# Moving the casts of shared blocks 2 and 3, and reordering DVE's routing, in a one-core attention and mixture-of-experts kernel

## The chip, the core and the metric

The kernel runs on one core of one Trainium2 chip. The metric is device time in microseconds (us), the median of several executions. Its engines are named as in the profile: PE (TensorE, matmuls), PEld (its weight loads), DVE (VectorE), ACT (ScalarE), POOL (GpSimd) and SP (SyncE, which here only issues DMAs).

## What is computed

One layer over x (4 batches of 128 tokens, 512 features): a cross-attention to 2048 context rows per batch, a causal self-attention with 16 heads and compressed queries and keys, and a mixture of experts. The change lies in the last part:

```python
x2 = layernorm(x).reshape(512, 512)
scores = sigmoid(x2 @ gate_w.T)                 # 16 experts
topk_idx, topk_w = ...                          # 4 experts of the best 2 of 4 groups, weights normed, x 2.5
routed = sum_e combine[:, e] * (relu(x2 @ up_w[e].T)**2 @ down_w[e].T)
shared = relu(x2 @ shared_up.T)**2 @ shared_down.T      # inner width 1024
x = x + routed + shared
```

## The kernel before

Every engine has its own program, written out by hand in the order in which it runs; semaphores (`wait_ge`, `then_inc`) tie them. An engine that waits holds back all that stands behind the wait.

Matmuls that need float32 accuracy are split in three: both operands have a high part, a cast made by ACT (`..._hi`), and a low part, what the cast left, a subtraction made by DVE or POOL (`..._lo`).

The shared expert is cut into four blocks of inner width 256. Blocks 0 and 1 are worked on early, in halves of 256 tokens (`up_half`, `first_down`, `down_half`, `relu_half`, `squared_half`, `gated_half`). Blocks 2 and 3 (`FIRST` is 2) come later over all 512 tokens (`up`, `down`, `squares`, `gated`). Their raw weights land in `raw`; `up_hi` and `down_hi` cast them on ACT into `u_w` and `d_w`, `up_lo` and `down_lo` make block 2's low parts on DVE, and POOL makes the low part of block 3's `u_w` in one instruction.

The last normalised rows of each batch (`normalise`, on DVE, writes `xn`; POOL's `last_rows` gives the inverse root and stores the rows) are transposed by PE (`rows_T`), cast (`rows_hi`, ACT), split (`rows_lo`, DVE, writes `xT_l`), and go to the router: `router` and `logits` on PE with `router_copy` and `router_exp` on ACT. With the fourth batch's exponential DVE begins the routing, a chain of short dependent instructions:

- `routing` ranks the experts and ends with `r_sel`, the selection;
- PE's `counts`, in the midst of `up(2)`, counts tokens per expert (`cnt_mm`);
- `weights` makes the weights of the chosen experts (to `cw_h`, `cw_l`);
- `rows_of_groups` makes each chosen entry's position from the counts (`r_more` to `group4`) and from it the tables `in_row` and `in_group` (`ent_ok`);
- PE's `entries` multiplies these tables (`ent_mm`);
- `slot_experts` says which expert each slot of 32 rows belongs to;
- `group_entries` reads the product and writes `from_row` and `to_row` (`idx_ok`).

POOL then gathers the rows of the first groups by an indirect DMA (`gather_rows`, into `xs`), PE transposes them (`group_rows_T`, L2071) within `down(2)` and the loop over 20 groups of 128 rows begins with `group_up` (L2102). SP loads the 16 routed experts' weights (`load_routed`, 1 MB each) as places come free; the loads of experts 5, 9 and 14 wait for the end of `down_half(1)`, those of 7, 13 and 15 stand behind a wait for `idx_ok`.

Of the kernel before, what the change touches and what calls it, by code (L numbers as in the profile page):

```python
# [25 lines left out]
P = 128  # L26
# [10 lines left out]
def layer_program(nc, x, ctx_in, ctxT_in, wqT, wkT, wv, wd, wu, woT, experts, bq, bk, bv, gate, bias_e,  # L37
# [41 lines left out]
    with ExitStack() as es:  # L79
# [388 lines left out]
        def _(sp):  # L468
# [84 lines left out]
            sp.wait_ge(acc_mm, FIRST)  # L553
            for e in (5, 9, 14):
                load_routed(e)
            sp.wait_ge(idx_ok, 1)
            load_routed(7)
            sp.wait_ge(up_mm, IC * NSH)
            load_routed(13)
# [18 lines left out]
        def _(pool):  # L578
# [97 lines left out]
            for u in range(13, 16):  # L676
                unit_weights(u)
            last_rows(2)
            last_rows(3)

            pool.wait_ge(o_mm, G)
# [7 lines left out]
            pool.wait_ge(u_hi, NSH)  # L689
            nc.gpsimd.tensor_tensor(u_part(NSH - 1, 1), raw[:, 1, 0:HALF], f32(u_part(NSH - 1, 0)), ALU.subtract).then_inc(u_lo_pool, 1)  # L690

            def gather_rows(s):
                if s >= NXS:
# [42 lines left out]
        def _(act_e):  # L736
# [235 lines left out]
            unit_exp(14)  # L972
            unit_copy(12)
            unit_exp(15)
            for u in range(13, 16):
                unit_copy(u)
            relu_half(0, 0)
            attended_hi(3)
            squared_half(0, 0)
# [2 lines left out]
            relu_half(1, 0)  # L982
            router_exp(2)
            squared_half(1, 0)
            for e in range(FIRST, NSH):
                up_hi(e)
                if e < NSH - 1:
                    down_hi(e)
            rows_hi(norm_no["last", 3], 3, bank[rows_bank(3)])
            router_copy(3)  # L990
            router_exp(3)
# [40 lines left out]
            def copy_up(g):  # L1032
                n = up_no(g, NQ - 1)
                if g == GS:
                    act_e.wait_ge(up_mm, IC * NSH)
                    act_e.wait_ge(acc_mm, NSH - 1)
                    for i in range(GS):
                        act_e.wait_ge(wx_in[i], 16 * NQ)
                third[g] = third_of(g)
                place_free(n)  # L1040
                copy(copies[n % NC][:], WX[:, bass.ds(third[g] * (2 * HALF), HALF)]).then_inc(up_third, 1)  # L1041
# [27 lines left out]
        def _(dve):  # L1069
# [100 lines left out]
            def routing():  # L1170
# [19 lines left out]
                V_.tensor_scalar(flat(r_sel), flat(r_rank), float(TOP_K), None, ALU.is_lt).then_inc(sel_ok, 1)  # L1190
                dve.wait_ge(sel_ok, 1)

            def weights():

                dve.wait_ge(u_lo_pool, 1)
# [4 lines left out]
                V_.scalar_tensor_tensor(out=r_cw[:], in0=r_w[:], scalar=ROUTED_SCALE, in1=r_sum[:].unsqueeze(2).to_broadcast([P, NB, NE]),  # L1200
                                        op0=ALU.mult, op1=ALU.mult)
                link(V_.tensor_tensor(r_is[:], flat(r_rank).unsqueeze(1).to_broadcast([P, TOP_K, NB * NE]),
                                      place_no[:].unsqueeze(2).to_broadcast([P, TOP_K, NB * NE]), ALU.is_equal))
# [9 lines left out]
            def rows_of_groups():  # L1213


                counts = bank[B_A][:, NB * NE:NB * NE + NE]
                dve.wait_ge(cnt_mm, 1)
                dve.wait_ge(numbers, 2)
                link(V_.tensor_tensor(r_more[:], counts.unsqueeze(2).to_broadcast([P, NE, MORE]),
                                      filled[:].unsqueeze(1).to_broadcast([P, NE, MORE]), ALU.is_gt))  # L1220
# [16 lines left out]
                link(V_.tensor_tensor(group4[:], pos4[:], row4[:], ALU.subtract))  # L1237
                V_.tensor_tensor(in_row[:], row_no[:].unsqueeze(1).to_broadcast([P, NK, P]),
                                 row4[:].unsqueeze(2).to_broadcast([P, NK, P]), ALU.is_equal)
                link(V_.tensor_tensor(r_eq[:], group_row[:].unsqueeze(1).to_broadcast([P, NK, NG]),  # L1240
                                      group4[:].unsqueeze(2).to_broadcast([P, NK, NG]), ALU.is_equal))
                V_.tensor_tensor(in_group[:, :, 0:NG], r_eq[:], entry_no[:].rearrange("p k b -> p (k b)").unsqueeze(2).to_broadcast([P, NK, NG]), ALU.mult)
                V_.tensor_tensor(in_group[:, :, NG:2 * NG], r_eq[:], f32(cw_h[:]).unsqueeze(2).to_broadcast([P, NK, NG]), ALU.mult)
                V_.tensor_tensor(in_group[:, :, 2 * NG:3 * NG], r_eq[:], f32(cw_l[:]).unsqueeze(2).to_broadcast([P, NK, NG]),
                                 ALU.mult).then_inc(ent_ok, 1)

            def slot_experts():
# [2 lines left out]
                link(V_.tensor_tensor(r_ended[:], row_no[:, 0:ND].unsqueeze(2).to_broadcast([P, ND, NE]),  # L1250
                                      r_end[:].unsqueeze(1).to_broadcast([P, ND, NE]), ALU.is_ge))
                link(V_.tensor_reduce(out=s_exp[:], in_=r_ended[:], op=ALU.add, axis=AX.X))
                link(V_.tensor_scalar(slot_expert[:], s_exp[:], float(NE - 1), None, ALU.min))

            def group_entries():

# [235 lines left out]
            attended_lo(2)  # L1492
            inverse_sums(14)
            inverse_sums(15)
            self_added(2)
            moments(l2, 2)
            normalise(l2, 2)
            attended_lo(3)
            rows_lo(l2, 2, bank[rows_bank(2)])
            gated_half(0, 0)  # L1500
            self_added(3)
            moments(l3, 3)
            gated_half(1, 0)
            normalise(l3, 3)
            up_lo(FIRST)
            rows_lo(l3, 3, bank[rows_bank(3)])
            down_lo(FIRST)
            dve.wait_ge(d_lo, 1)

            routing()  # L1510
            gated_half(0, 1)
            weights()
            gated_half(1, 1)
            rows_of_groups()
            gated(FIRST)
            slot_experts()
            group_entries()

# [101 lines left out]
        def _(pe):  # L1620
# [96 lines left out]
                            between()  # L1717
                    last.then_inc(up_mm, 1)

            def down_tile(e, b, first=False, final=False):  # L1720
                for m in range(IC):
                    o = m * D
                    last = split_mm(bank[B_ACC[b]][:], (inner(gh, gh2, e, m)[:, tok(b)], inner(gl, gl2, e, m)[:, tok(b)]),
                                    (d_part(e, 0)[:, o:o + D], d_part(e, 1)[:, o:o + D]), first and m == 0, final and m == IC - 1)
# [8 lines left out]
                    last = down_tile(e, b, final=final)  # L1733
                last.then_inc(acc_mm, 1)

            def up_half(e, h, m, between=None):

                pe.wait_ge(ulo_first, 2 * e + 2)
                for c in range(DC):
# [4 lines left out]
                    if between is not None and c == 1:  # L1744
                        between()
                if m == IC - 1:
                    last.then_inc(up_mm, 1)

# [11 lines left out]
                pe.wait_ge(exp_ok, UNITS - 2)  # L1760
                up_half(e, 0, m)

            def first_down(e, b):
# [6 lines left out]
                down_tile(e, b, first=e == 0)  # L1770

            def pair_scores(u):

# [241 lines left out]
            first_down(0, 0)  # L2015
            rows_T(norm_no["last", 3], bank[rows_bank(3)])
            first_down(1, 1)
            first_down(1, 0)
            router(3)

            for e in range(FIRST):
                pe.wait_ge(relu_ok, FIRST)
                for m in range(IC):
                    up_half(e, 1, m, (lambda: logits(3)) if e == m == 0 else None)
            pe.wait_ge(rexp_ok, NB)

            def down_half(e):
# [34 lines left out]
            def group_rows_T(g):  # L2062
# [1 line left out]
                if g == 0:  # L2064
                    pe.wait_ge(relu_ok, IC * FIRST + 2)
                elif g == 1:
                    pe.wait_ge(idx_ok, 1)
                else:
                    pe.wait_ge(xsT_ok, g - 1)
                for c in range(DC):  # L2070
# [160 lines left out]
```

## Time and profile before

| | us |
|---|---|
| median of 3 runs | 354.42 (354.0 to 355.52) |
| the profiled execution's own time | 356.54 |
| its span in the trace | 354.8 |
| busy: PE / DVE / ACT / POOL | 331.3 / 240.7 / 191.0 / 97.7 |

The profile is one execution, whose own time lies 2.1 us over the median. Busy shares are means over stages; what counts for the change is the stretch from about 190 to 250 us, in which shared blocks are worked on by PE while DVE makes the routing, before the loop over groups.

### The profile page before, as it was taken

How to read it: one execution, taken by the hardware profiler on the slowest of the kernel's cores; microseconds unless marked ns; L12 is line 12 of the kernel's file. 1: busy time of each engine (PE TensorE's matmuls, PEld its weight loads, DVE VectorE, ACT ScalarE, POOL GpSimd, SP SyncE). 2: the span in 40 equal slices, each digit the busy share in tenths (PEclk: the TensorE clock that was granted, in tenths of full speed). 3: DMA queues.
4: the chain of work that ended last, by engine and by line, in shares of the span. 5: the costliest groups of instructions: out<-in, count | busy, mean ns of one | idle time of the engine just before them, and what ended most of it. 6: DMA issues, size and time to landing. Idle time of an engine off the chain costs nothing.

```text
span 354.8 us, 6991 instructions
## 1 busy us (share of the span) xinstructions
PE 331.3 (93%) x2522; PEld 231.8 (65%) x2522; DVE 240.7 (68%) x480; ACT 191.0 (54%) x432; POOL 97.7 (28%) x114
## 2 busy tenths in 40 slices
PE   6999989999999998997899899897999999999995
PEld 4988756677777756766689778685544444444453
DVE  2885789655589547749885469970546777778586
ACT  2366765525566476466776453311146777777510
POOL 3600400000001311217583150014346755522000
PEclk9999999999999999999999999998999999999999
DMA  6984499975422229026041463699635643421483
GB/s 230 395 328 177 173 374 412 414 258 196 157 92 90 91 90 325 2 101 285 2 151 61 158 258 127 240 402 393 232 96 176 212 150 121 134 101 61 145 330 119
DMA packets 17185, 69.70 MB, mean 196 GB/s; under 512 B 2816, under 2 KB 3328, under 8 KB 14592
## 3 DMA queue, kind: packets, MB, share of 16 engines
q1 hardware_dynamic: 12768, 56.93, 42.6%
q0 software_dynamic: 3520, 11.54, 9.6%
q10 hardware_dynamic: 864, 0.79, 0.7%
q8 instruction: 21, 0.34, 0.4%
q14 instruction: 12, 0.10, 0.1%
HBM read 61.91 MB, written 7.34 MB: 195 GB/s over the span
## 4 chain that ended last, share of the span: by engine, by line
PE 66%; DVE 18%; ACT 7%; issue 4%; DMA 4%; DVEq 0%; POOL 0%; ACTq 0%; POOLq 0%
PE bank L2102 10%; PE bank L2134 10%; PE bank L1953 8%; PE bank L1625 6%; PE bank L1627 6%; PE bank L1626 6%; PE bank L2071 3%; DVE res L1602 2%; DMA xs<-x_rows,from_row 2%; PE bank L1837 2%; DMA raw<-in_wkT 2%; PE bank L1897 2%; PE bank L1794 2%; DVE cT L1313 1%; PE bank L1784 1%
## 5 line engine op out<-in xcount | busy, mean ns | idle before, releaser
L1953 PE MATMUL bank<-ring,wT 128*128 128x384 f32 x128 | 44.0, 487 | 0.7 <-ACT wT L907 0.7
L2102 PE MATMUL bank<-WX,xsT 128*32 128x256 f32 (+1 forms) x256 | 36.4, 380 | 0.0
L695 POOL DMA_INDIRECT xs<-x_rows,from_row x20 | 21.9, 1094 | 52.7 <-DVE to_row L1267 26.1
L2134 PE MATMUL bank<-WX,hsT 128*32 128x512 f32 (+1 forms) x128 | 36.2, 595 | 0.0
L1313 DVE TENSOR_TENSOR cT<-ring_T,cT 128x512 fp32r<-128x512 f32 x45 | 30.0, 709 | 6.5 <-ACT cT L759 6.5
L1953 PEld LDWEIGHTS bank<-ring,wT 128*128 128x128 f32 x128 | 23.6, 190 | 14.2 <-ACT wT L907 0.9
L759 ACT CAST cT<-ring_T 128x512 fp32r<-128x512 f32 x48 | 27.0, 618 | 4.6 <-PE bank L1627 4.5
L2102 PEld LDWEIGHTS bank<-WX,xsT 128*32 128x32 f32 x256 | 17.1, 110 | 18.9 <-issue 8.3
L1549 DVE COPY copy<-WX 128x1024 f32 x32 | 21.3, 709 | 11.8 <-PE bank L2134 6.8
L2102 PE MATMUL bank<-copy,xsT 128*32 128x256 f32 x384 | 29.3, 380 | 0.0
L2134 PE MATMUL bank<-copy,hsT 128*32 128x512 f32 x192 | 29.1, 595 | 0.0
L605 POOL TENSOR_TENSOR rstd<-var,mhalf 128x1 f32<-128x1 f32 x12 | 7.4, 617 | 73.2 <-DVE var L1095 73.2
L1525 DVE COPY xsT<-bank 128x512 f32<-128x512 f32 x20 | 13.1, 685 | 18.0 <-PE bank L2071 18.0
L1556 DVE COPY copy<-WX 128x1024 f32 x32 | 21.3, 709 | 5.7 <-PE bank L2102 4.0
L702 POOL DMA_INDIRECT y_rows<-ys,to_row x16 | 18.3, 1145 | 12.8 <-ACT ys L1017 10.4
L2134 PEld LDWEIGHTS bank<-WX,hsT 128*32 128x32 f32 x128 | 8.2, 109 | 20.2 <-issue 19.9
L1041 ACT COPY copy<-WX 128x1024 f32 x16 | 16.8, 1048 | 8.4 <-PE bank L2134 7.2
L1625 PE MATMUL bank<-cT,qk_h 128*128 128x512 f32 x48 | 20.0, 417 | 0.2 <-POOL cT L623 0.2
L1627 PE MATMUL bank<-cT,qk_l 128*128 128x512 f32 x48 | 18.9, 393 | 0.0
L1626 PE MATMUL bank<-cT,qk_h 128*128 128x512 f32 x48 | 18.8, 391 | 0.0
L1004 ACT ACTIVATE hs<-bank 128x256 f32<-128x256 f32 x20 | 7.7, 386 | 19.5 <-PE bank L2102 19.2
L1625 PE MATMUL bank<-xT_l,u_w 128*128 128x256 f32 (+2 forms) x56 | 18.0, 322 | 0.0
(302 smaller groups left out, 884.6 us busy)
## 6 DMA issues: line engine op xcount, KB each, us to landing
WX<-in_experts SPq DMA_DIRECT2D x16, 1024.0 KB, 6.4
ring_T<-in_ctxT SPq DMA_DIRECT2D x16, 768.0 KB, 7.4
ring<-in_ctx SPq DMA_DIRECT2D x16, 768.0 KB, 5.0
WX<-y_rows SPq DMA_DIRECT2D x4, 1024.0 KB, 9.3
raw<-in_experts SPq DMA_DIRECT2D x3, 1024.0 KB, 4.8
raw<-in_wqT SPq DMA_DIRECT2D x4, 256.0 KB, 5.8
res<-in_x SPq DMA_DIRECT2D x4, 256.0 KB, 8.0
raw<-in_woT SPq DMA_DIRECT2D x1, 1024.0 KB, 5.1
```

The lines of the kernel that those rows point to most:

```text
L695: nc.gpsimd.indirect_dma_start(out=xs[:, s % NXS, :], out_offset=None, in_=x_rows, in_offset=bass.IndirectOffsetOnAxis(ap=from_row[:, s:s ...
L702: nc.gpsimd.indirect_dma_start(out=y_rows, out_offset=bass.IndirectOffsetOnAxis(ap=to_row[:, s:s + 1], axis=0), in_=ys[:, s % NYS, :], in_ ...
L759: copy(cT[:, g % 2, 0, t, :], ring_T[:, g % RING_T, t, :]).then_inc(cThi_ok, 1)
L1313: V_.tensor_tensor(cT[:, g % 2, 1, t, :], ring_T[:, g % RING_T, t, :], f32(cT[:, g % 2, 0, t, :]), ALU.subtract).then_inc(cTlo_ok, 1)
L1549: V_.tensor_copy(copies[n % NC][:], WX[:, bass.ds(middle[g][q - 1] * (2 * HALF), HALF)]).then_inc(up_copied, 1)
L1556: V_.tensor_copy(copies[n % NC][:], WX[:, bass.ds(values[q - 1] * (2 * HALF) + HALF, HALF)]).then_inc(down_copied, 1)
L1625: mm(dst, a[0], b[1], start=start, stop=False)
L1626: mm(dst, a[0], b[0], start=False, stop=False)
L1627: return mm(dst, a[1], b[0], start=False, stop=stop)
L1953: last = mm(bank[B_O][:, 0:TD], wT[:, g % 2, k * P:(k + 1) * P], ring[:, g % RING, k, :], start=(c == 0 and k == 0), stop=(c == NCH - 1 an ...
L2102: last = mm(bank[B_H[g % 2]][q * SLOT:(q + 1) * SLOT, 0:IC * P], xsT[:, g % 2, c * P + q * SLOT:c * P + (q + 1) * SLOT], w, start=c == 0, ...
L2134: last = mm(bank[B_Y[g % 2]][q * SLOT:(q + 1) * SLOT, :], hsT[:, g % 2, m * P + q * SLOT:m * P + (q + 1) * SLOT], w, start=m == 0, stop=m ...
```

## The change

1. ACT: `up_hi(2)`, `up_hi(3)` and `down_hi(2)`, 128x1024 each, move from behind `squared_half(1, 0)` to places between the copies of the last attention units.
2. DVE: `up_lo(2)` moves ahead of `self_added(2)` and `down_lo(2)` behind `normalise(l2, 2)`; `normalise(l3, 3)` now stands ahead of `gated_half(1, 0)`. The wait for `d_lo` falls away.
3. POOL: block 3's low part moves from behind the index constants to between `last_rows(2)` and `last_rows(3)`.
4. DVE: `rows_of_groups` is cut in two: `positions` (to `group4`) now comes ahead of `weights`, the rest stays behind it. The comparison `r_is`, which both use, becomes `places`, right behind `routing`. `gated_half(1, 1)` stands between `positions` and `weights`.
5. DVE: `slot_experts` moves behind `group_entries` and raises `idx_ok` to 2. PE's second `group_rows_T`, ACT's first `copy_up` and SP's load of expert 7 now wait for 2; POOL's gathers still wait for 1.
6. PE: `router(3)` moves ahead of `first_down(1, 0)`, and `logits(3)` into the middle of it.

```diff
@@ sync
-            sp.wait_ge(idx_ok, 1)
+            sp.wait_ge(idx_ok, 2)
             load_routed(7)
@@ scalar
-            for u in range(13, 16):
-                unit_copy(u)
+            unit_copy(13)
+            up_hi(FIRST)
+            up_hi(FIRST + 1)
+            unit_copy(14)
+            down_hi(FIRST)
+            unit_copy(15)
             relu_half(0, 0)
...
             squared_half(1, 0)
-            for e in range(FIRST, NSH):
-                up_hi(e)
-                if e < NSH - 1:
-                    down_hi(e)
             rows_hi(norm_no["last", 3], 3, bank[rows_bank(3)])
@@ vector
-                link(V_.tensor_scalar(slot_expert[:], s_exp[:], float(NE - 1), None, ALU.min))
+                V_.tensor_scalar(slot_expert[:], s_exp[:], float(NE - 1), None, ALU.min).then_inc(idx_ok, 1)
+                dve.wait_ge(idx_ok, 2)
...
             routing()
+            places()
             gated_half(0, 1)
+            positions()
+            gated_half(1, 1)
             weights()
-            gated_half(1, 1)
             rows_of_groups()
             gated(FIRST)
+            group_entries()
             slot_experts()
-            group_entries()
@@ tensor
             first_down(1, 1)
-            first_down(1, 0)
             router(3)
+            first_down(1, 0, lambda: logits(3))
```

How the instructions stand, first on DVE between the moments of batch 3 and the start of the routing. `gl` is a `gated_half`, `xn` a `normalise`, `u_w` is `up_lo(2)`, `d_w` `down_lo(2)`, `xT_l` `rows_lo`, and `r_g` and `r_c` are the first rows of `routing`. Before:

```order
L1095 TENSOR_SCALAR var<-mv 128x1
L1149 TENSOR_TENSOR gl<-act,gh 128x2x256
L1105 TENSOR_SCALAR xn<-res,mv,rstd 128x512
L1085 TENSOR_TENSOR u_w_74<-raw,u_w_74 128x1024
L1110 TENSOR_TENSOR xT_l<-bank,xT_h 128x4x128
L1089 TENSOR_TENSOR d_w_78<-raw,d_w_78 128x1024
L1174 MEMSET r_g 128x16
L1174 MEMSET r_c 128x64
```

In the changed kernel, at the same place:

```order
L1095 TENSOR_SCALAR var<-mv 128x1
L1105 TENSOR_SCALAR xn<-res,mv,rstd 128x512
L1149 TENSOR_TENSOR gl<-act,gh 128x2x256
L1110 TENSOR_TENSOR xT_l<-bank,xT_h 128x4x128
L1174 MEMSET r_g 128x16
L1174 MEMSET r_c 128x64
```

The two subtractions of 128x1024 are gone from here, and `xn` no longer stands behind `gl`. The second place is DVE in the changed kernel between the last two softmax units (`hrd`) and the low part of batch 3's attention (`aT_last`), where they now stand, around the residual (`res`) and moments of batch 2:

```order
L1138 RECIPROCAL hrd<-hden 128x4 x2
L1085 TENSOR_TENSOR u_w_74<-raw,u_w_74 128x1024
L1368 TENSOR_TENSOR res<-bank,res 128x512
L1093 BN_STATS stats<-res 128x6
L1094 BN_AGGR mv<-stats 128x2
L1095 TENSOR_SCALAR var<-mv 128x1
L1105 TENSOR_SCALAR xn<-res,mv,rstd 128x512
L1089 TENSOR_TENSOR d_w_78<-raw,d_w_78 128x1024
L1358 TENSOR_TENSOR aT_last<-bank,aT_last 128x512
```

Before, `res` followed directly on `hrd` and `aT_last` on `xn`. The third place is DVE at the end of the routing: `r_end` to `slot_expert` are `slot_experts`, `s_ent` to `s_token` are `group_entries`, and POOL's gathers are let go by `to_row`. Before:

```order
L1145 TENSOR_TENSOR gl_83<-act,gh_82 128x512 x2
L1249 TENSOR_TENSOR r_end<-r_base,r_nt 128x16
L1250 TENSOR_TENSOR r_ended<-row_no,r_end 128x1024
L1252 TENSOR_REDUCE s_exp<-r_ended 128x64
L1253 TENSOR_SCALAR slot_expert<-s_exp 128x64
L1259 COPY s_ent<-bank 128x20
```

In the changed kernel, from `to_row` on:

```order
L1275 SCALAR_TENSOR_TENSOR to_row<-s_ent,s_free 128x20
L1278 CAST s_row<-from_row 128x4
L1279 TENSOR_TENSOR s_token<-s_token,s_row 128x4
L1256 TENSOR_TENSOR r_end<-r_base,r_nt 128x16
L1257 TENSOR_TENSOR r_ended<-row_no,r_end 128x1024
L1259 TENSOR_REDUCE s_exp<-r_ended 128x64
L1260 TENSOR_SCALAR slot_expert<-s_exp 128x64
L1534 COPY xsT<-bank 128x512 x2
```

The four rows of `slot_experts` now stand behind `to_row`, ahead of the first use of the gathered rows (`xsT`).

## Rows read from the trace of the kernel before

**Rows 1.** The page: span, and the clock granted to PE in 40 slices, in tenths.
```profile
span 354.8 us, 6991 instructions
...
PEclk9999999999999999999999999998999999999999
```
**Rows 2.** Timeline of PE: start us, us, engine, line, operation, count, [idle before <-releaser].
```profile
207.42 0.66 PE L1632 MATMUL bank<-ident,xn 128*128 128x128 f32 x4 [0.51 <-DVE xn L1105]
...
219.11 0.30 PE L2039 MATMUL bank<-r_sel,upper 128*128 128x64 f32 x1 [0.20 <-DVE r_sel L1190]
...
219.57 0.59 PE L2043 MATMUL bank<-r_sel,ones 128*128 128x16 f32 x4
...
226.03 0.50 PE L1625 MATMUL bank<-d_w,gh 128*128 128x512 f32 x1 [1.55 <-DVE r_pos L1231]
...
231.84 1.97 PE L2051 MATMUL bank<-in_group,in_row 128*128 128x60 f32 x16
...
245.96 1.11 PE L2071 MATMUL bank<-ident,xs 128*128 128x128 f32 x4 [2.24 <-DMA xs<-x_rows,from_row]
...
249.90 3.66 PE L2102 MATMUL bank<-WX,xsT 128*32 128x256 f32 x64
```
**Rows 3.** Stretch behind the gather: length, busy by engine, granted clock, DMA share, GB/s.
```profile
246.00:249.30 3.30, 3.30 (x10) 2.74 (x11) 0.69 (x1) 0.00 (x0) 0.95 (x1) 0.50 0.86 351
```
**Rows 4.** Chain that ended last, from the selection to the gather: start us, us.
```profile
218.86 0.20 DVE r_sel L1190
...
219.09 0.69 DVE gl L1149
...
220.85 0.34 DVE r_is L1202
...
223.16 0.41 DVE r_more L1219
...
231.39 0.40 DVE in_group L1244
...
232.99 0.10 DVE r_end L1249
...
235.63 0.21 DVE slot_expert L1253
...
237.81 8.10 DMA xs<-x_rows,from_row
```
**Rows 5.** Timeline of DVE ahead of the routing.
```profile
207.28 1.22 DVE L1085 TENSOR_TENSOR u_w<-raw,u_w 128x1024 fp32r<-128x1024 f32 x1
209.53 0.69 DVE L1110 TENSOR_TENSOR xT_l<-bank,xT_h 128x512 fp32r<-128x512 f32 x1 [1.03 <-ACT xT_h L752]
210.13 2.65 DVE L1089 TENSOR_TENSOR d_w<-raw,d_w 128x1024 fp32r<-128x1024 f32 x1
```
**Rows 6.** Timeline of POOL, the same stretch.
```profile
204.64 0.56 POOL L605 TENSOR_TENSOR rstd<-var,mhalf 128x1 f32<-128x1 f32 x1 [7.11 <-DVE var L1095]
...
209.28 2.41 POOL L690 TENSOR_TENSOR u_w<-raw,u_w 128x1024 fp32r<-128x1024 f32 x1
```
**Rows 7.** Timeline of ACT.
```profile
193.95 0.59 ACT L848 COPY hwT_last<-bank 128x512 f32<-128x512 f32 x1 [2.46 <-PE bank L1794]
195.82 0.59 ACT L848 COPY hwT_odd<-bank 128x512 f32<-128x512 f32 x1 [1.27 <-PE bank L1794]
...
206.08 1.04 ACT L745 CAST u_w<-raw 128x1024 fp32r<-128x1024 f32 x1
...
208.91 0.58 ACT L752 CAST xT_h<-bank 128x512 fp32r<-128x512 f32 x1
...
212.42 0.18 ACT L891 ACTIVATE r_exp<-bank 128x16 f32<-128x16 f32 x1 [0.82 <-PE bank L1884]
```
**Rows 8.** Source line of the gathers, all 20.
```profile
DMA to landing us min/median/max: 3.4/3.7/9.0
```
**Rows 9.** DMA issues between 239 and 240 us: KB each, us to landing.
```profile
WX<-in_experts SPq DMA_DIRECT2D x1, 1024.0 KB, 9.8
```

More of the change, by code:

```diff
@@ L678, in _ @@
             last_rows(2)
+            pool.wait_ge(u_hi, NSH)
+            nc.gpsimd.tensor_tensor(u_part(NSH - 1, 1), raw[:, 1, 0:HALF], f32(u_part(NSH - 1, 0)), ALU.subtract).then_inc(u_lo_pool, 1)
             last_rows(3)
@@ L1038, in copy_up @@
                         act_e.wait_ge(wx_in[i], 16 * NQ)
+                if g == GS:
+                    act_e.wait_ge(idx_ok, 2)
                 third[g] = third_of(g)
@@ L1191, in routing, with places @@
                 dve.wait_ge(sel_ok, 1)
+            def places():
+                link(V_.tensor_tensor(r_is[:], flat(r_rank).unsqueeze(1).to_broadcast([P, TOP_K, NB * NE]),
+                                      place_no[:].unsqueeze(2).to_broadcast([P, TOP_K, NB * NE]), ALU.is_equal))
             def weights():
-                dve.wait_ge(u_lo_pool, 1)
                 link(V_.tensor_tensor(flat(r_w), f32(flat(r_sel)), flat(r_sco), ALU.mult))
@@ L1200, in weights @@
                 V_.scalar_tensor_tensor(out=r_cw[:], in0=r_w[:], scalar=ROUTED_SCALE, in1=r_sum[:].unsqueeze(2).to_broadcast([P, NB, NE]),
-                                        op0=ALU.mult, op1=ALU.mult)
-                link(V_.tensor_tensor(r_is[:], flat(r_rank).unsqueeze(1).to_broadcast([P, TOP_K, NB * NE]),
-                                      place_no[:].unsqueeze(2).to_broadcast([P, TOP_K, NB * NE]), ALU.is_equal))
+                                        op0=ALU.mult, op1=ALU.mult).then_inc(cnt_ok, 1)
+                dve.wait_ge(cnt_ok, 2)
                 by_place(cw4, r_cw)
@@ L1211, in by_place, with positions @@
                 link(V_.tensor_reduce(out=dst[:], in_=r_at[:].rearrange("p k (b e) -> p (k b) e", b=NB), op=ALU.add, axis=AX.X))
-            def rows_of_groups():
+            def positions():
                 counts = bank[B_A][:, NB * NE:NB * NE + NE]
@@ L1218, in rows_of_groups @@
                 dve.wait_ge(numbers, 2)
+                dve.wait_ge(u_lo_pool, 1)
                 link(V_.tensor_tensor(r_more[:], counts.unsqueeze(2).to_broadcast([P, NE, MORE]),
@@ L1237, in rows_of_groups @@
                 link(V_.tensor_tensor(group4[:], pos4[:], row4[:], ALU.subtract))
+            def rows_of_groups():
                 V_.tensor_tensor(in_row[:], row_no[:].unsqueeze(1).to_broadcast([P, NK, P]),
@@ L1494, in _ @@
             inverse_sums(15)
+            up_lo(FIRST)
             self_added(2)
@@ L1497, in _ @@
             normalise(l2, 2)
+            down_lo(FIRST)
             attended_lo(3)
@@ L1502, in _ @@
             moments(l3, 3)
+            normalise(l3, 3)
             gated_half(1, 0)
-            normalise(l3, 3)
-            up_lo(FIRST)
             rows_lo(l3, 3, bank[rows_bank(3)])
-            down_lo(FIRST)
-            dve.wait_ge(d_lo, 1)
             routing()
+            places()
             gated_half(0, 1)
+            positions()
+            gated_half(1, 1)
             weights()
-            gated_half(1, 1)
             rows_of_groups()
             gated(FIRST)
+            group_entries()
             slot_experts()
-            group_entries()
             def group_rows(g):
@@ L1718, in up, with down_tile @@
                     last.then_inc(up_mm, 1)
-            def down_tile(e, b, first=False, final=False):
+            def down_tile(e, b, first=False, final=False, between=None):
                 for m in range(IC):
+                    if m and between is not None:
+                        between()
                     o = m * D
@@ L1734, in down, with up_half @@
                 last.then_inc(acc_mm, 1)
-            def up_half(e, h, m, between=None):
+            def up_half(e, h, m):
                 pe.wait_ge(ulo_first, 2 * e + 2)
@@ L1743, in up_half @@
                                     (xT_h[:, c, half(h)], xT_l[:, c, half(h)]), c == 0, c == DC - 1)
-                    if between is not None and c == 1:
-                        between()
                 if m == IC - 1:
@@ L1761, in first_up, with first_down @@
                 up_half(e, 0, m)
-            def first_down(e, b):
+            def first_down(e, b, between=None):
                 pe.wait_ge(dlo_first, 2 * e + 2)
@@ L1769, in first_down @@
                     pe.wait_ge(rexp_ok, NB - 1)
-                down_tile(e, b, first=e == 0)
+                down_tile(e, b, first=e == 0, between=between)
             def pair_scores(u):
@@ L2023, in _ @@
                 for m in range(IC):
-                    up_half(e, 1, m, (lambda: logits(3)) if e == m == 0 else None)
+                    up_half(e, 1, m)
             pe.wait_ge(rexp_ok, NB)
@@ L2066, in group_rows_T @@
                 elif g == 1:
-                    pe.wait_ge(idx_ok, 1)
+                    pe.wait_ge(idx_ok, 2)
                 else:
```

2 lines of the change are left out of this document (removed).

## The prediction

> **What bounds the kernel now.** I read the page first, for the span and the clock [rows 1]. PE is busy nearly all the time, and its clock is at full speed in all slices but one, so time is lost where PE waits or runs slow. Then I read PE's timeline around the change [rows 2]. The reader is to see three waits between 204 and 250 us: 0.51 us for the fourth batch's normalised rows (`xn`) at 207.42, 1.55 us for `r_pos` at 226.03, and 2.24 us for the first gathered rows at 245.96. The selection costs only 0.20 us at 219.11. The last wait costs twice: in the 3.30 us behind it the granted clock is 0.50, the lower level of 1.2 GHz [rows 3], so PE did there what takes 1.65 us at full clock. The other two waits were not followed by a lower clock, as the only slow slice is the one near 245 us [rows 1]. Next I followed the chain that ended last [rows 4]. It is DVE without a pause from the selection to `in_group`, then `gl` and `slot_experts`, then `group_entries`, POOL's issue, and 8.10 us of gather. Last I read DVE, POOL and ACT ahead of the routing [rows 5 to 7], to see what the moved casts cost where they are and what room there is where they go.
>
> **The casts at their new places.** On ACT, `up_hi(2)` and `up_hi(3)` take about 1.04 us each and fall into an idle stretch of 2.46 us, `down_hi(2)` into one of 1.27 us [rows 7]. ACT waited for PE there, so I cost them at nothing; were the raw weights late, the copies behind them would be late by as much. On DVE, `up_lo(2)` takes 1.22 us [rows 5] right behind the last `hrd`, where DVE has nothing else until PE's projection; I cost it at 0 to 0.2 us of delay for `res`, which has slack before PE wants its rows. `down_lo(2)` should take 1.22 us as well, the same shape. In the kernel before it took 2.65 us: POOL's low part of `u_w`, also 128x1024, ran from 209.28 to 211.69, and `down_lo` ended at 212.78, 1.09 us after it [rows 5, 6]. So DVE stood still for 1.43 us. `rows_lo`, which reads PSUM, took its 0.69 us in the midst of POOL's instruction and was not held [rows 5]. The Trainium skill (SBUF — State Buffer, Who interferes with whom) has the rule: DVE's second SBUF port pair is shared with GpSimd under an exclusive lock, and whoever comes second waits for the whole instruction. The trace agrees, with 1.43 us lost. By that rule moving POOL's instruction up is no gain by itself: it may hold DVE at the new place. POOL was idle for 7.11 us up to 204.64, that is from 197.53, just after it stored the rows of batch 2 [rows 6]; DVE's `down_lo(2)` follows the same `xn` without such a store ahead of it, so it comes first and POOL, which nobody waits for there, comes second. Cost 0; the other outcome is a rival below. POOL's 2.41 us end long before it has to make the next inverse root at 204.64.
>
> **The way to the selection.** `xn` of batch 3 no longer waits for ACT's squares: its inverse root was there at 205.20 [rows 6], so `rows_T` loses its wait and starts at about 206.9 instead of 207.42. It takes 0.66 us [rows 2]; ACT, now free, casts at 207.6 instead of 208.91 [rows 7], and `rows_lo` follows 0.62 us later as before, from 208.2 to 208.9 (before to 210.22) [rows 5]. From there to the end of the exponential it took 2.38 us before (to 212.60 [rows 7]); with the router ahead of `first_down(1, 0)` at most that, so it ends at 210.8 to 211.3. DVE started the routing at 212.78, when `down_lo` let it go, and ended `r_sel` at 219.06 [rows 4, 5], 6.28 us. So the selection is there at about 217.3.
>
> **The counts.** PE got to `counts` at 218.91 without the wait, 11.5 us after `rows_T`; with `rows_T` at 206.9 it gets there at 218.4, which is later than the selection. The end of `counts` is 1.05 us further on (219.57 and 0.59, less 219.11 [rows 2]), at 219.5. DVE has only `places` (0.34) and one `gated_half` (0.69) to do from 217.3 [rows 4], so it now stands idle for a good 1 us: a third of the work taken off the chain ahead of the routing turns into a new wait for PE.
>
> **From the counts to the entries.** Between the selection (219.06) and the end of `in_group` (231.79) DVE ran 12.73 us without a pause [rows 4]. Of these `r_is` and one `gated_half` now lie ahead of the counts, and 12.73 - 0.34 - 0.69 = 11.7 us are left. So `in_group` ends at 231.2: 0.6 us earlier, for which I take 0.3 to 1.1 (the upper end if PE gets to `counts` by some tenths earlier). PE's wait at 226.03 goes: `r_pos` is done 2.87 us after `r_more` begins [rows 2, 4], at 222.4, and PE ends `up(2)` only at 223.8 (218.4 plus 5.37 from `counts` to 224.48). But what PE gains there it gives back at `entries`. `down_half` takes 5.6 to 5.8 us (226.03 to 231.84), to 229.5, and PE then waits about 1.7 us for `in_group`. So moving `positions` ahead of `weights` buys PE nothing by itself.
>
> **From the entries to the gather.** `entries` start at 231.25 and take 1.97 us, to 233.2; `gl` is done by then (1.20 us from 231.2). `slot_experts`, 2.85 us (232.99 to 235.84), no longer stands before `group_entries`, and from 235.84 to the gather's issue it was 1.97 us [rows 2, 4]. So the gather is issued at 235.2 instead of 237.81. PE wants the rows when `up(3)` and three tiles of `down(2)` are done: before, from 231.84 to 245.96 less 2.24, 11.9 us [rows 2]; now at 243.1. With the 8.10 us of before the rows land at 243.3; with the median of all gathers, 3.7, at 238.9; with the longest, 9.0, at 244.2 [rows 8]. Load 7, which was issued ahead of the gather, now comes about 2 us behind it, so I take some 6 us: hidden, and the 2.24 us wait is gone, and with it the half clock.
>
> **The sum.** 0.6 (entries earlier) + 2.24 (gather hidden) + 1.65 (clock kept) = 4.5 us. `group_up` starts at 245.4 instead of 249.90 [rows 2], and behind it the loop over groups is the same work: expert 15's weights and the copies are let go by PE's own progress. Against the profiled 356.54 us that is 352.0. That execution lies 2.1 us over the median. If the timed ones lost the clock as it did, the median of 354.42 goes to 349.9; if they did not (their spread of 1.5 us would fit), only 2.85 us are to be had, and it goes to 351.6. I take 351.0.
>
> **Rivals.**
> *The new wait costs the clock.* PE now waits about 1.7 us at `entries`, between the 1.55 us that kept the full clock and the 2.24 us that lost it [rows 1 to 3]. If it loses it, 3.3 us at half speed cost 1.65 us: 352.6, on the edge of what can be told from no change. Near to the 1.55, so 20%.
> *The gather stays late.* It lands after 9.0 us, or POOL's issue is held by `slot_experts`, now beside it, for as much as `down_lo` was held, 1.43 us: with 8.10 us that is 244.7, 1.6 us late, and 352.6 at most. Against it speaks that load 7 is out of the way. 7%.
> *POOL comes first at the lock.* By the rule of the SBUF page `down_lo(2)` would then stand still for up to 2.41 us [rows 6], `aT_last` behind it, and PE's last projection: 351.0 + 2.2 = 353.2. It takes a `down_lo` that is 0.9 us later than I reckon. 8%.
> *Slower: late weights.* Load 7 now waits for `slot_experts`, to about 237.4, and 13 and 15 stand behind it on SP's queue. `group_up` of the second group needs it at about 247.2 (half of 3.66 us behind 245.4 [rows 2]). The longest of those loads took 9.8 us [rows 9], to 247.2, just in time. Each further us is a us lost; slower than now by 0.5% needs a landing 5 us later, 14.8 us after its issue, which nothing in the trace reaches. 5%.
>
> **How the numbers follow.** 0.5% of the median is 1.8 us, about what a measurement of this kernel tells from no change: faster is below 352.65, slower above 356.2. The forecast (60%) is faster; of the two rivals at 352.6 most counts as faster with the other terms' spread, 20 of 27; the lock rival is same. So faster 0.80, same 0.15, slower 0.05. The range reaches from 349.2 (all timed executions lost the clock, and 1.1 instead of 0.6 us at the entries) to 353.2 (lock).
>
> **What would show it.** In the changed profile: `down_lo(2)` at 1.2 us and POOL's low part behind it; `rows_T` without a wait; DVE idle for about 1 us before `r_more`; no wait of PE before `down_half`, one of 1.5 to 2 us before `entries`; the gather issued 2.6 us earlier and not waited for; full clock up to `group_up`. A wait of PE at L2071 or at L2102, or a clock of 0.50 behind `entries`, would make it wrong.

## The result and the profile after

The changed kernel took 353.65 us in the median (350.51 to 354.66, 15 runs), the kernel before beside it 354.24 us (353.13 to 355.67, 15 runs): a ratio of 0.9955 [0.9933, 0.9977], 0.45% less. The forecast was 351.0 us, in a range from 349.2 to 353.2. The 15 times lie in two heaps: seven from 350.51 to 352.38, eight from 353.65 to 354.66. The median is the lowest of the upper heap, so that the medians alone differ by only 0.17%. The profiled execution, 353.81 us, is of the upper one. One execution of the kernel before, of 840.51 us beside a later experiment, does not enter the ratios.

The page of the changed kernel, span and granted clock:

```profile
span 352.1 us, 6990 instructions
...
PEclk9899999999999999999999999969999999999999
```

The dent near 245 us [rows 1] has gone, and a deeper one stands in the slice ahead of it, from 229 to 238 us. PE's timeline shows what is there (columns as in [rows 2]); the first row, the last output projection, is an anchor behind which all kernels here have the same work up to the routing:

```profile
199.09 0.47 PE L1634 MATMUL bank<-wo_w,aT_last 128*128 128x512 f32 x1 [0.89 <-issue]
...
206.14 0.60 PE L1641 MATMUL bank<-ident,xn 128*128 128x128 f32 x4
...
217.70 0.19 PE L2048 MATMUL bank<-r_sel,upper 128*128 128x64 f32 x1
...
222.81 0.40 PE L1634 MATMUL bank<-d_w,gh 128*128 128x512 f32 x1
...
230.53 3.22 PE L2060 MATMUL bank<-in_group,in_row 128*128 128x60 f32 x16 [2.10 <-DVE in_group L1251]
...
245.38 0.60 PE L2080 MATMUL bank<-ident,xs 128*128 128x128 f32 x4
...
247.74 3.66 PE L2111 MATMUL bank<-WX,xsT 128*32 128x256 f32 x64
```

The four waits of [rows 2] are gone: none at `rows_T` (206.14), at `counts` (217.70), ahead of `down_half` (222.81) or at the gathered rows (245.38). One is new, 2.10 us ahead of the entries, and the entries take 3.22 us instead of 1.97. The clock in the stretches before, at and behind them (columns as in [rows 3]):

```profile
226.00:230.90 4.90, 2.79 (x15) 2.06 (x13) 4.77 (x8) 0.00 (x0) 0.00 (x0) 1.00 1.00 371
230.90:234.30 3.40, 3.40 (x17) 3.30 (x17) 1.26 (x6) 0.00 (x0) 0.00 (x0) 0.51 1.02 422
234.30:237.60 3.30, 3.30 (x10) 2.53 (x9) 3.10 (x10) 0.00 (x0) 1.85 (x1) 0.50 0.97 410
237.60:241.00 3.40, 3.40 (x16) 2.77 (x15) 0.51 (x2) 1.23 (x2) 2.50 (x3) 0.97 0.69 219
```

For 6.7 us the granted clock is 0.50, the lower level of 1.2 GHz; PE did there what takes 3.35 us at the full one. The kernel before had 3.3 us of it, behind the gather [rows 3].

DVE, at the low parts' new place, ahead of `r_more`, and in `slot_experts`:

```profile
196.03 1.22 DVE L1089 TENSOR_TENSOR d_w<-raw,d_w 128x1024 fp32r<-128x1024 f32 x1
...
218.69 0.41 DVE L1223 TENSOR_TENSOR r_more<-bank,filled 128x240 f32<-128x240 f32 x1 [1.24 <-PE bank L2052]
...
235.44 1.23 DVE L1257 TENSOR_TENSOR r_ended<-row_no,r_end 128x1024 f32<-128x1024 f32 x1
```

POOL, its low part and the first gather:

```profile
197.04 2.43 POOL L680 TENSOR_TENSOR u_w<-raw,u_w 128x1024 fp32r<-128x1024 f32 x1
...
235.74 1.85 POOL L693 DMA_INDIRECT xs<-x_rows,from_row  x1 [28.50 <-DVE to_row L1275]
```

`down_lo(2)` takes 1.22 us instead of 2.65 [rows 5], and POOL comes second. DVE stands idle 1.24 us for the counts.

Executions start unevenly: PE reached the anchor at 199.68 us in the first profile of the kernel before and at 198.84 in a second, at 199.09 here. So traces are compared below by the distance from the anchor to `group_up`, where everything around the change has been paid for or not; from there to the end of the span they all take 104.1 to 105.0 us. A profile is one execution, and not always a typical one: that of "weights first" is the slowest of its six (350.95 us), those of "+ 8 matmuls", "casts only" and "slot experts last only" are the fastest of theirs (350.98, 351.34 and 351.83 us), and that of "positions only" lies 1.4 us under its median. The last four columns are of the profiles.

| kernel | timed median, us (runs) | ratio to before [95%] | anchor to `group_up` | PE's wait at the entries | at clock 0.50, behind the anchor | PE's wait for gathered rows |
|---|---|---|---|---|---|---|
| before, two profiles | 354.24 to 354.55 | 1 | 50.22, 49.56 | 0 | 3.3, some 3.4 | 2.24, 2.21 |
| changed, two profiles | 353.65 (15) | 0.9955 [0.9933, 0.9977] | 48.65, 47.02 | 2.10, 2.09 | 6.7, 3.4 | 0 |
| + 8 matmuls in the wait | 351.25 (6) | 0.9908 [0.9882, 0.9935] | 45.49 | 0.22 | 0 | 0 |
| + 3 matmuls in the wait | 351.51 (8) | 0.9927 [0.9903, 0.9951] | 45.51 | 1.39 | 0 | 0 |
| entries inside `up(3)` | 351.30 (6) | 0.9898 [0.9870, 0.9926] | 45.61 | 0.68 | 0 | 1.30 |
| weights first | 349.88 (6) | 0.9859 [0.9832, 0.9887] | 45.03 | 0 | 0 | 0.74 |
| casts only | 352.11 (7) | 0.9928 [0.9902, 0.9953] | 46.20 | 0 | 0 | 1.62 |
| slot experts last only | 352.34 (6) | 0.9943 [0.9923, 0.9964] | 47.20 | 0 | 0 | 0.5 |
| positions only | 353.96 (12) | 0.9985 [0.9966, 1.0005] | 47.88 | 2.05 | 3.4 | 0 |
| casts and positions | 353.73 (12) | 0.9965 [0.9938, 0.9991] | 48.65 | 2.09 | 6.8 | 0 |
| before + 8 matmuls at the gather | 354.19 (12) | 0.9991 [0.9978, 1.0005] | 49.16 | 0 | 0 | 0.52 |
| weights first, load 14 later | 349.56 (4) | 0.9862 [0.9837, 0.9887] | 44.02 | 0 | 0 | 0 |

### The profile page after: what moved, and what is told of

It reads as the page before. It is cut to its first block, busy times and chain, and to the rows that moved or that the text cites. A ratio compares the mean times of both kernels' runs of the same rounds, so it can differ in the third digit from the quotient of the medians.

```text
span 352.1 us, 6990 instructions
## 1 busy us (share of the span) xinstructions
PE 331.0 (94%) x2522; PEld 232.4 (66%) x2522; DVE 239.0 (68%) x480; ACT 191.0 (54%) x432; POOL 99.7 (28%) x114
## 4 chain that ended last, share of the span: by engine, by line
PE 74%; DVE 14%; ACT 6%; issue 3%; DMA 2%; DVEq 0%; POOL 0%; ACTq 0%
PE bank L2111 10%; PE bank L2143 10%; PE bank L1634 9%; PE bank L1636 8%; PE bank L1962 8%; PE bank L1635 8%; PE bank L2080 3%; DVE res L1611 2%; PE bank L1846 2%; DMA raw<-in_wkT 2%; PE bank L1906 2%; PE bank L1803 2%; DVE cT L1321 1%; PE bank L1793 1%; PE bank L2122 1%
## 5 line engine op out<-in xcount | busy, mean ns | idle before, releaser
L693 POOL DMA_INDIRECT xs<-x_rows,from_row x20 | 23.1, 1154 | 53.8 <-DVE to_row L1275 28.5
L1634 PE MATMUL bank<-xT_l,u_w 128*128 128x256 f32 (+2 forms) x56 | 18.8, 335 | 0.0
L1636 PE MATMUL bank<-xT_h,u_w 128*128 128x256 f32 (+2 forms) x56 | 18.2, 325 | 0.0
```

The lines of the kernel that those rows point to most:

```text
L693: nc.gpsimd.indirect_dma_start(out=xs[:, s % NXS, :], out_offset=None, in_=x_rows, in_offset=bass.IndirectOffsetOnAxis(ap=from_row[:, s:s ...
L1634: mm(dst, a[0], b[1], start=start, stop=False)
L1636: return mm(dst, a[1], b[0], start=False, stop=stop)
```

## The experiments

### Is it the clock? Matmuls in the new wait

Theory: the new wait itself costs nothing, as PE would have had to wait for the entries anyhow; what the change lost is the clock behind it. The rival: what it lost is elsewhere (the later gather issue, late weights), and a filled wait changes nothing.

```diff
             down_half(1)
+            for _ in range(8):
+                mm(bank[B_W][:], xT_h[:, 0, 0:P], xT_h[:, 0, :], start=True, stop=True)
             entries()
```

> The changed kernel with 8 extra matmuls (128x512, into a PSUM bank that nobody reads before up(3) starts it afresh) between down_half(1) and entries, where PE waits 2.10 us for in_group. Nothing else moves; the extra work takes about 1.9 us of that wait. Theory A (the clock: the wait lets the granted clock fall to 0.50 for 6.7 us, which costs 3.35 us): clock 1.00 behind entries, the 16 matmuls of entries in 1.8 us instead of 3.2, group_up 3.3 us earlier than in the changed kernel, median about 350.4 us, ratio to before 0.989. Theory B (what is lost is the wait itself, or the gather, and the clock record is only a sign of it): no change, about 353.6 us, ratio 0.9955.

Measured 351.25 us. PE's rows in this kernel:

```profile
228.50 2.01 PE L2069 MATMUL bank<-xT_h 128*128 128x512 f32 x8
...
230.74 1.97 PE L2060 MATMUL bank<-in_group,in_row 128*128 128x60 f32 x16 [0.22 <-DVE in_group L1251]
```

The entries start no earlier (31.43 us behind the anchor, in the changed kernel 31.44), but take 1.97 us, and `group_up` is 3.16 us nearer. Behind the wait the clock stays at full speed:

```profile
230.00:232.00 2.00, 1.78 (x15) 1.35 (x13) 1.89 (x4) 0.00 (x0) 0.00 (x0) 1.00 1.00 373
232.00:234.00 2.00, 2.00 (x13) 1.76 (x13) 1.12 (x10) 0.00 (x0) 0.00 (x0) 1.00 1.01 422
```

The programs of DVE and POOL were left as they were, so this is the clock. The median lies 0.85 us above theory A's 350.4 us: the timed executions of the changed kernel did not all lose the 3.35 us of its profile, as its second profile below shows. Three matmuls instead of eight tell the wait's length from what follows it:

> The changed kernel with three matmuls of 128x512 ahead of the entries instead of eight; their results are not read. They fill about 0.7 us of the 2.10 us wait, so some 1.4 us are left, less than the 1.55 us that kept the clock at 1.00 in the kernel before. Theory A1 (the length of the wait decides whether the clock falls): full clock up to the groups, entries 1.97 us, 351.3 us, ratio 0.991. Theory A2 (what decides is that small 60-column matmuls come behind a wait, whatever its length): 0.50 for some us behind the entries, 353.6 us, ratio 0.9955.

Measured 351.51 us; the entries and the clock behind them:

```profile
230.87 1.97 PE L2060 MATMUL bank<-in_group,in_row 128*128 128x60 f32 x16 [1.39 <-DVE in_group L1251]
```

```profile
230.80:234.20 3.40, 3.33 (x23) 3.06 (x24) 2.40 (x13) 0.00 (x0) 0.00 (x0) 1.00 0.99 417
```

With a wait of 1.39 us the clock stays, the same small matmuls behind it. Seven of the eight timed executions lie at or below 352.24 us, one at 354.65. A2 falls; A1 is borne out in this profile.

### The changed kernel and the kernel before, profiled again

> The changed kernel, a second profiled execution. Its timed ones lie in two heaps, seven from 350.5 to 352.4 us and eight from 353.6 to 354.7. Theory A (what lies between the heaps is the clock behind the new wait): a profiled execution of some 351.5 us has 1.00 behind the entries or at most 3.3 us at 0.50, one of some 354 us 6.7 us at 0.50. Theory G (the landing of the gathers makes the heaps): the clock is alike in both, and TensorE waits for the gathered rows in the slower one.

351.74 us. PE's rows, and the clock from the wait's end on:

```profile
229.86 1.97 PE L2060 MATMUL bank<-in_group,in_row 128*128 128x60 f32 x16 [2.09 <-DVE in_group L1251]
...
245.46 3.66 PE L2111 MATMUL bank<-WX,xsT 128*32 128x256 f32 x64
```

```profile
229.80:232.00 2.20, 2.14 (x17) 2.08 (x18) 1.34 (x4) 0.00 (x0) 0.00 (x0) 0.99 1.00 421
232.00:235.40 3.40, 3.40 (x10) 2.65 (x9) 3.16 (x13) 0.00 (x0) 1.58 (x1) 0.51 1.01 422
235.40:238.70 3.30, 3.30 (x16) 2.66 (x15) 0.79 (x2) 1.23 (x2) 2.39 (x4) 1.00 0.96 349
```

The same kernel and the same wait, but 3.4 us at 0.50 instead of 6.7, and `group_up` 1.63 us nearer to the anchor; half of the 3.3 us less is 1.65. Another 0.65 us is the earlier start. Neither profile waits for gathered rows, so theory A is borne out for these two executions; that the other timed ones split for this reason is likely, not shown. The mean granted clock of each of the 15 timed executions is on record: of the upper heap seven have 0.982 to 0.984 and one 0.989, of the lower heap four have 0.990 to 0.993 and three 0.984. So eleven of the 15 fit theory A; the mean takes in falls elsewhere in the kernel too, and for the other four the cause stays open.

> The kernel before, a second profiled execution. The first took 356.54 us, above every timed one (353.13 to 355.95). Theory H (its 2.24 us wait for the first gather, with the 3.3 us at 0.50 behind it, is a late landing that the timed executions don't have): some 354.4 us, the first gather lands in less than its 8.10 us, the wait is below 2 us and the clock stays at 1.00. Theory J (the wait is there in all of them): wait 2.2 us and 0.50 behind it again, whatever the time.

354.74 us, with the wait and the lower clock behind it again (gather 8.1 us):

```profile
245.07 0.66 PE L2071 MATMUL bank<-ident,xs 128*128 128x128 f32 x4 [2.21 <-DMA xs<-x_rows,from_row]
```

```profile
245.00:246.40 1.40, 1.33 (x8) 1.19 (x9) 0.57 (x1) 0.00 (x0) 0.00 (x0) 1.00 1.01 415
246.40:249.00 2.60, 2.60 (x16) 1.54 (x18) 0.62 (x2) 0.00 (x0) 1.21 (x2) 0.50 0.86 304
249.00:250.00 1.00, 1.00 (x20) 0.44 (x16) 1.00 (x3) 0.00 (x0) 0.69 (x1) 0.58 0.90 315
```

Theory J holds for the two profiles, not for all executions. Of the 53 timed ones of the kernel before that stand beside the experiments, four have a mean granted clock of 1.000, which leaves no room for 3.3 us at 0.50 (the first profile, with them, has 0.995). They took 353.34 to 353.89 us, only 0.7 to 1.1 us under the medians of their rounds. Of the 1.8 us between the two profiles, 0.84 is the later anchor.

### Which part of the change brings the wait

Undoing part 4 alone (`positions` goes back behind `weights`, and the comparison of `places` into it; casts early and slot experts last stay). The calls on DVE, without the lines that moved between the functions:

```diff
-            places()
             gated_half(0, 1)
-            positions()
-            gated_half(1, 1)
             weights()
+            gated_half(1, 1)
+            positions()
             rows_of_groups()
```

> The changed kernel with part 4 of the change undone: DVE makes weights before positions again, as in the kernel before; casts, slot experts and router stay changed. If positions ahead of weights only trades the wait of PE (theory A): weights (2.5 us) fill DVE's idle 1.24 us at the counts, in_group ends about 1.5 us earlier, PE waits some 0.3 us before down_half and 0.2 us before entries, no fall of the clock, 353.65 - 3.35 - 1.5 = 348.8 us, ratio 0.985. Theory B (positions first is what gains, since PE no longer waits 1.55 us for r_pos): slower than the changed kernel, 354 us or more, ratio 1.00.

Measured 349.88 us, the best but for a variant of it that can't be told from it. DVE around the counts:

```profile
216.76 0.20 DVE L1190 TENSOR_SCALAR r_sel<-r_rank 128x64 fp32r<-128x64 f32 x1
...
220.45 0.69 DVE L1149 TENSOR_TENSOR gl<-act,gh 128x512 fp32r<-128x512 f32 x1
221.06 0.40 DVE L1219 TENSOR_TENSOR r_more<-bank,filled 128x240 f32<-128x240 f32 x1
```

PE in the same kernel:

```profile
199.76 0.47 PE L1629 MATMUL bank<-wo_w,aT_last 128*128 128x512 f32 x1 [0.89 <-issue]
...
223.94 0.50 PE L1629 MATMUL bank<-d_w,gh 128*128 128x512 f32 x1 [0.28 <-DVE r_pos L1231]
...
229.75 1.97 PE L2055 MATMUL bank<-in_group,in_row 128*128 128x60 f32 x16
...
244.21 0.66 PE L2075 MATMUL bank<-ident,xs 128*128 128x128 f32 x4 [0.74 <-DMA xs<-x_rows,from_row]
```

The weights now fill the time in which DVE would stand idle for the counts: `r_more` has no wait, and the entries start 29.99 us behind the anchor instead of 31.44. PE's wait at the entries is gone, and there is only one of 0.28 us ahead of `down_half`. So once the casts are early, positions first is a loss. The median is 1.1 us off its expectation; in the profile, the slowest of the six executions, PE waits 0.74 us for the second gather, the next bound there.

The parts alone and in pairs say the same. "Casts only" is parts 1 to 3 and 6, the other two are one part each on the kernel before:

> The kernel before with parts 1 to 3 and 6 alone (casts, low parts, router order); weights before positions and slot experts before the group entries as before. DVE starts the routing 2.2 us earlier and never waits, so in_group and entries come 2.2 us earlier; the gather still stands behind slot_experts and load 7, lands after about 8 us, and PE still waits about 2.2 us for it, with the clock at 0.50 behind that wait: 354.24 - 2.2 = 352.0 us, ratio 0.994. Theory B (the casts are hidden anyway): 354.2 us, ratio 1.00. If the gather is shortened too: below 351.

> The kernel before with the slot experts behind the rows of the groups alone (part 5); casts and weights stay where they were. Theory A (what the change gives is the earlier first gather, what it loses is TensorE's clock at the new wait): there is no new wait here, and VectorE reaches the tokens of the entries some 2.6 us earlier (about 233.8), so the first gather is issued at about 235, the second at about 237 with some 8 us of landing; TensorE's 2.24 us wait and the stretch at 0.50 behind it are mostly gone. 351.4 us (350.6 to 352.2), ratio about 0.9915. Theory B (the order of the routing alone brings nothing, the moved casts do): 354.4 us, ratio 1.000.

> The kernel before with the positions ahead of the weights alone (part 4). Both theories: no wait ahead of down_half, a new wait of about 1.8 us ahead of the entries instead; the first gather is no earlier, since the slot experts still stand ahead of it. Theory A: the clock falls to 0.50 behind the new wait, but entries and up(3) that are slower only use up the 2.24 us wait for the gather: 353.9 to 354.8 us, ratio 0.998 to 1.001. Theory B (the clock's 3.3 us add to what stands): 357.7 us, ratio 1.009.

> The changed kernel with the slot experts ahead of the entries of the groups again (parts 1 to 4, without part 5). Theory E (positions first leave VectorE idle ahead of r_more, in_group ends some 1.4 us later than with the weights first, and TensorE's wait of about 2.1 us there costs the clock; behind that slowed work the gather's earlier issue is worth little): 353.9 us, ratio 0.999, against 0.993 for parts 1 to 3 alone. Theory F (the parts add up as they do alone, 2.3 us for the casts and 0.4 us for the positions): 351.7 us, ratio 0.9925.

Measured 352.11, 352.34, 353.96 and 353.73 us. Casts and slot experts last gain 2.3 and 2.0 us alone and 4.5 together: they add up. The first has its expected time, but not by the expected path: in its profile PE waits 1.62 us for the gather instead of 2.2, and the clock stays at 1.00 behind it. The second is 0.14 us past theory A's range and far from B (PE's wait for gathered rows fell to 0.5 us). Positions only fit theory A in time. The profile:

```profile
231.25 1.97 PE L2060 MATMUL bank<-in_group,in_row 128*128 128x60 f32 x16 [2.05 <-DVE in_group L1251]
...
244.48 0.60 PE L2080 MATMUL bank<-ident,xs 128*128 128x128 f32 x4
```

```profile
233.20:236.60 3.40, 3.40 (x10) 2.63 (x10) 3.16 (x13) 0.00 (x0) 0.00 (x0) 0.50 1.01 422
```

The clock falls, but PE then finds its gathered rows. In this execution they landed after 5.9 us instead of 8.1, at 243.1 us, 1.4 us before PE wanted them. At full clock PE would have come some 1.7 us sooner (an estimate, half of the 3.4 us) and waited 0.3 us. So it was mostly the earlier landing that took the wait away here; that the slowed stretch uses up the 2.24 us wait where the gather lands as late as before fits the median, but no profile shows it. The pair of casts and positions lies between E and F, nearer to E (its interval reaches to 0.9991, and F's 0.9925 is outside); its profile has 6.8 us at 0.50:

```profile
231.30:234.70 3.40, 3.40 (x15) 3.11 (x15) 3.26 (x6) 0.00 (x0) 0.00 (x0) 0.51 1.01 422
234.70:238.10 3.40, 3.40 (x10) 2.63 (x9) 1.10 (x10) 0.00 (x0) 1.32 (x2) 0.50 1.00 400
```

E's 353.9 us is met within 0.2 us, with timed executions from 351.06 to 355.73. From anchor to `group_up` it is 48.65 us, what the whole change had in the profile with 6.7 us at 0.50. There the earlier gather of part 5 brought nothing, as PE came too late to need it.

### What bounds it when the clock is kept

> The changed kernel with entries issued within up(3), behind its first 6 matmuls, instead of ahead of it: 1.4 us of work that PE has to do anyway lie in the wait for in_group, of which 0.7 us are left. Theory A: the clock stays at 1.00, and 1.4 us of the wait are gone: 353.65 - 3.35 - 1.4 = 348.9 us, ratio 0.985. Theory B: only the 1.4 us: 352.2 us, ratio 0.994.

```diff
-            entries()
             pe.wait_ge(relu_ok, FIRST + 2)
-            up(3)
+            up(3, entries)
```

Measured 351.30 us, nearer to B's 352.2 than to A's 348.9. The clock is 1.00, as A has it, but what was gained at the entries is lost at the second gather:

```profile
230.65 1.97 PE L2060 MATMUL bank<-in_group,in_row 128*128 128x60 f32 x16 [0.68 <-DVE in_group L1251]
240.95 0.60 PE L2079 MATMUL bank<-ident,xs 128*128 128x128 f32 x4
244.25 0.66 PE L2079 MATMUL bank<-ident,xs 128*128 128x128 f32 x4 [1.30 <-DMA xs<-x_rows,from_row]
```

Gathers hold "casts only" (the first) and "weights first" (the second) too. One experiment took a load of 1 MB out of their way:

```diff
-            for e in (5, 9, 14):
+            for e in (5, 9):
                 load_routed(e)
             sp.wait_ge(idx_ok, 2)
             load_routed(7)
+            load_routed(14)
```

> The version with the weights first (the change without part 4) and the load of expert 14 moved behind the load of the first slot's expert. Theory C (the second gather lands some 8 us after its issue since 1 MB loads are ahead of it in the queues): with one load fewer ahead, it lands about 2 us earlier, TensorE no longer waits 0.7 us for it, and its rows are turned at about 243.5: 349.2 us, ratio 0.984 to the kernel before, against 0.986 for the weights first alone. Theory D (the gather's own time sets its landing): 349.9 us, ratio 0.986. Slower than that if expert 14's late weights hold group 3.

Measured 349.56 us, ratio 0.9862 against 0.9859 for the version without it: no difference that can be told. The profile does show the wait gone (`group_rows_T(1)` 43.49 us behind the anchor instead of 44.45):

```profile
240.71 0.60 PE L2076 MATMUL bank<-ident,xs 128*128 128x128 f32 x4
242.54 0.60 PE L2076 MATMUL bank<-ident,xs 128*128 128x128 f32 x4
243.07 3.66 PE L2107 MATMUL bank<-WX,xsT 128*32 128x256 f32 x64
```

Whether the timed executions keep that 1 us stays open, and so does C against D.

### The old wait, filled

```diff
-            down(2, lambda: group_rows_T(0), final=True)
+            def filled_rows_T():
+                pe.wait_ge(relu_ok, IC * NSH)
+                for _ in range(8):
+                    mm(bank[6][:], xT_h[:, 0, 0:P], xT_h[:, 0, :], start=True, stop=True)
+                group_rows_T(0)
+            down(2, filled_rows_T, final=True)
```

> The kernel before with eight matmuls of 128x512 into a free bank in place of its 2.24 us wait for the first gather; their results are not read. Theory A (a wait of 2.24 us costs the stretch at 0.50 behind it, 1.65 us): the clock stays at 1.00 and the time is 352.8 us, ratio 0.995. Theory B (the timed executions, whose gathers land at other times, do not lose the clock there, or what is gained is lost at the next wait): 354.4 us, ratio 1.000.

Measured 354.19 us, as theory B has it (354.4). The profile shows a clock of 1.00 behind the gather and the rows no earlier:

```profile
245.65 0.66 PE L2071 MATMUL bank<-ident,xs 128*128 128x128 f32 x4 [0.52 <-DMA xs<-x_rows,from_row]
...
248.44 3.66 PE L2102 MATMUL bank<-WX,xsT 128*32 128x256 f32 x64
```

`group_up` is 0.4 to 1.1 us nearer to the anchor than in the two profiles of the kernel before, but the timed gain is 0.18 us, at most 0.8 by the interval. So the full 1.65 us for the clock at this place is not confirmed. Where the gather lands early, the eight matmuls (2.0 us) hold PE themselves, so this run can't say what the clock alone is worth there.

## Why the prediction was wrong

Times of the changed profile are put on the clock of the first profile of before by adding 0.59 us, the difference of the anchors.

- **The casts**: as forecast. The low part of `d_w` takes 1.22 us and POOL's stands behind it; `rows_T` has no wait. The rival on the lock didn't happen here.
- **Selection, counts, DVE's idle time**: `counts` at 218.29 (forecast 218.4), DVE idle for 1.24 us (a good 1), `in_group` done 0.73 us earlier (0.6). But the text took the idle time as given by the earlier casts. It takes both: neither "weights first" nor "positions only" has a wait at `r_more`. With the casts early, the weights are the work that would have filled it, worth 1.45 us at the entries.
- **"Moving `positions` ahead of `weights` buys PE nothing by itself"**: too kind. It cost: with casts and slot experts last in place, 349.88 us (weights first) stand against 353.65 (positions first).
- **The new wait**: forecast some 1.7 us, measured 2.10, as PE started `down_half` at 223.40 instead of 223.8. This is the step that failed: the sum takes the full clock as kept up to `group_up` and puts nothing for its loss behind this wait. The runs show it lost there, for 6.7 and 3.4 us in the two profiles, and kept when the wait is filled: 353.65 becomes 351.25 us. The rival "The new wait costs the clock" had this, with 20% for being near to the 1.55 us that kept it, and with too small a price.
- **Its price**: 1.65 us was read from the one stretch in the trace of before. The two profiles have 3.4 and 6.7 us at 0.50, 1.7 and 3.35 us. With the latter all of `entries` but the first 0.4 us and 3.85 us behind them run slow, `group_up` comes at 248.33 instead of 245.4, and of 4.5 us 1.6 are left in the profile.
- **The gather**: not waited for, as forecast, though it was issued 1.1 us later than reckoned. It landed after 4.2 us (forecast some 6). POOL's issue took 1.85 us instead of the 1.06 of the kernel before: `r_ended`, two operands from SBUF, ran beside it to 236.67. The Trainium skill (SBUF — State Buffer, Who interferes with whom) says that a DVE instruction with two SBUF inputs contends with a GpSimd instruction that reads SBUF, and that the shared port pair is an exclusive lock. The traces agree, with 0.79 us more: the first issue, which reads `from_row`, took 1.85 us in all eight profiles with `slot_experts` behind `group_entries` and 1.06 us in all six with them ahead. The rival "The gather stays late" had this hold, with 1.43 us; nobody waited for it. Late weights did not show either.
- **The sum**: with the clock kept, by either filled wait, `group_up` is 4.7 us nearer than in the first profile of before and 4.1 than in the second (forecast 4.5). The timed gain is only 3.2 and 3.0 us. That 351.25 and 351.51 us lie so near to the forecast 351.0 is in part luck, as 351.0 was a choice between 349.9 and 351.6. The 1.65 us for the clock behind the gather did not show in the timed executions: filling the old wait gave 0.18 us. The lower end of the range is off by its own sum: 1.1 instead of 0.6 us at the entries takes 349.9 to 349.4, not to 349.2. Nor did the prediction see that the second gather is the next bound.

## What to carry to other kernels

When a reordering moves a wait of the matmul engine to another place, price the clock behind the new place too, and read from the traces which waits kept it, in more than one execution: the same wait can lose it in one and keep it in the next. A wait between one that kept it and one that lost it is not a side case. Ask what work fills an engine's idle time before moving that work behind it. And try the parts of a change apart: here the change without one of its six parts gained 1.4% instead of 0.45% (by the ratios).

## What the runs showed of the hardware

- Between 205 and 262 us, PE's waits of 1.30 to 1.62 us (seven over the 14 profiles) left the clock at 1.00, and those of 2.05 to 2.24 us (six) were followed by 0.50; none between was seen there. But the length of a wait alone does not decide it. Ahead of the change, every profile has the same two waits of PE, of 1.00 to 1.04 and 0.38 to 0.42 us, which end between 162.5 and 166.1 us. In five of the 14 the clock fell there for 3.4 us (both kernels with eight matmuls, entries inside `up(3)`, positions only, and the second profile of the kernel before); in nine it stayed at 1.00. The second profile of the kernel before:

```profile
162.00:164.00 2.00, 1.41 (x20) 1.27 (x22) 1.76 (x5) 1.24 (x4) 1.42 (x2) 1.00 1.00 410
164.00:166.00 2.00, 1.62 (x18) 1.08 (x20) 1.97 (x4) 0.15 (x1) 0.36 (x1) 0.63 0.26 107
166.00:168.00 2.00, 2.00 (x34) 1.54 (x27) 1.61 (x5) 2.00 (x10) 1.80 (x2) 0.52 0.00 0
```

- The same wait of 2.1 us cost 3.4 us at 0.50 in two profiles and 6.7 to 6.8 in two others. In the short ones the fall came 1.9 to 2.1 us behind the wait's end, in the long ones 0.4 to 0.8 us. What sets this was not tried. So the price that one profile shows is one of at least two.
- The first gather, of the same shape in nearly the same program, landed after 4.2 to 8.2 us (13 profiles; one does not show it). In the 6 us from its issue the DMA engines were busy for 0.81 of the time in the profile with 4.2 us, and for 0.99 to 1.02 in the six with 7.4 us and more.
